# A mirrored four-way fold of a circular filter, with the first half row staged in PSUM and the gathers reordered

### What is the reference?

```python
xn = layernorm(x)                                    # 16384 tokens x 512
x1 = ifft(fft(xn) * filt).real                       # circular filter along the 512
bits = (sigmoid(x1 @ W_el + b_el) > 0.5)             # 24 bits a token
s = x1 + golay_correct(bits) @ W_le + b_le
probs = softmax(xn @ router_w.T)                     # 8 experts
topk_vals, topk_idx = top_k(probs, 2)
g = silu(sum over both of (xn @ expert[topk_idx] + probs_at) * topk_weight)
out = x + s * g
```

### What was edited?

The filter and the expert weights get a mirrored fold. The sums and the differences of the two half rows are both kept (`sides`), and each is folded once more with its right half read backwards, which gives four blocks of 128 columns. The filter becomes four blocks of 128 x 128, `cq_hi` and `cq_lo`, and its result is unfolded by two wider operations with a backward write. The expert weights' rows are reordered on the host by the same mirror and folded once more in the kernel. In the main stage ScalarE copies the first half of a gathered row to PSUM at the end of its step (`half_copy`), and VectorE reads it there; ScalarE copies the next gather index at the head of its step instead of the end; GpSimd gathers the information rows at the head of its step, after a wait for the gate of this tile, and the token rows where both were gathered before.

```diff
         raw2, uv2, o2, ysb2, s2, sg2 = (two(xb, U * E + 2 * E * i) for i in range(6))
-        yp2 = raw2[:, :, H:E]
+        sides, folded = (raw2[:, i].rearrange("p (s h) -> p s h", s=2) for i in range(2))
         z2, g2 = (two(arena, 2 * E * i) for i in range(2))
         t2 = two(spare, 4 * E)
...
@@ -514,13 +514,17 @@
 
                 w = raw[:, e % LH]
                 pool.wait_ge(ld_w[e % LH], 16 * (e // LH + 1))
-                G.tensor_tensor(diff[:, DIFF_AT[e]], w[:, 0:CH], w[:, CH:C], ALU.subtract).then_inc(wdiff_ready, 1)
+                d = diff[:, DIFF_AT[e]]
+                G.tensor_tensor(d, w[:, 0::2], w[:, 1::2], ALU.add).then_inc(wadd_ready, 1)
+                pool.wait_ge(norm_ready, e + 1)
+                G.tensor_tensor(w[:, 1::2], w[:, 0::2], w[:, 1::2], ALU.subtract).then_inc(wdiff_ready, 1)
+                pool.wait_ge(wadd_ready, 1)
+                G.tensor_tensor(quart[:, e, 0], d[:, 0], d[:, 1], ALU.add)
+                G.tensor_tensor(quart[:, e, 1], d[:, 0], d[:, 1], ALU.subtract).then_inc(wadd_ready, 1)
                 pool.wait_ge(wdiff_ready, 1)
-                pool.wait_ge(norm_ready, e + 1)
-                G.tensor_tensor(w[:, 0:CH], w[:, 0:CH], w[:, CH:C], ALU.add).then_inc(wadd_ready, 1)
-                pool.wait_ge(wadd_ready, 1)
-                G.tensor_tensor(quart[:, e, 0], w[:, 0], w[:, 1], ALU.add)
-                G.tensor_tensor(quart[:, e, 1], w[:, 0], w[:, 1], ALU.subtract).then_inc(pool_halves, 1)
+                pool.wait_ge(wadd_ready, 2)
+                G.tensor_tensor(d[:, 0], w[:, 1], w[:, 3], ALU.add)
+                G.tensor_tensor(d[:, 1], w[:, 1], w[:, 3], ALU.subtract).then_inc(pool_halves, 1)
 
             def scatter(i, buf):
...
@@ -554,11 +556,15 @@
                 pool.wait_ge(info_stored[b], 16 * (R // 2))
 
 
-            def gather(k):
+            def gather_rows(k):
 
                 tokens = bass.IndirectOffsetOnAxis(ap=gidx[:, k:k + 1], axis=0)
                 pool.indirect_dma_start(out=x2[:, k], out_offset=None, in_=x_rows, in_offset=tokens,
                                         bounds_check=N - 1, oob_is_err=False).then_inc(ld_x2[k], 16)
+
+            def gather_info(k):
+
+                tokens = bass.IndirectOffsetOnAxis(ap=gidx[:, k:k + 1], axis=0)
                 pool.indirect_dma_start(out=inf2[:, k], out_offset=None, in_=info_dram, in_offset=tokens,
                                         bounds_check=N - 1, oob_is_err=False).then_inc(ld_x2[k], 16)
 
@@ -567,6 +573,10 @@
                                         in_=o2[:, k % 2], in_offset=None,
                                         bounds_check=N - 1, oob_is_err=False).then_inc(stored[k % 2], 16)
 
+            def gather(k):
+                gather_rows(k)
+                gather_info(k)
+
             def extra_gather(n):
 
                 pool.wait_ge(gidx_ready, n + U + 1)
@@ -576,17 +586,20 @@
 
             def step(i, k, last=False, single=False):
                 m, j, b = (i - XR) * U + k, i * U + k, k % 2
+                if not last:
+                    pool.wait_ge(gidx_ready, j + U + 1)
+                    pool.wait_ge(g_ready, m + 1)
+                    pool.sem_inc(g_seen, 1)
+                    gather_info(k)
                 pool.wait_ge(sg_ready, m + 1)
                 if not (first_main(i) and k < 2):
                     pool.wait_ge(stored[b], 16 * ((i - XR) * (U // 2) + k // 2))
                 G.tensor_tensor(o2[:, b], sg2[:, b], x2[:, k], ALU.add).then_inc(o_ready, 1)
                 pool.wait_ge(sidx_ready, m + 1)
-                if not last:
-                    pool.wait_ge(gidx_ready, j + U + 1)
                 pool.wait_ge(o_ready, m + 1)
                 pool.sem_inc(o_seen, 1)
                 if not last:
-                    gather(k)
+                    gather_rows(k)
                 scatter_out(k)
             for k in range(1, U):
                 pool.wait_ge(gidx_ready, k + 1)
...
@@ -739,6 +749,12 @@
                 after(act, x_scaled, n - U + 1)
                 nc.scalar.activation(cab[:, k, 0:1], inf2[:, k, c:c + 1], ACT.Copy, scale=tq[:, 7, n:n + 1]).then_inc(coef_ready, 1)
 
+            def half_copy(i, k):
+                n = i * U + k
+                act.wait_ge(ld_x2[k], landed(i, k))
+                act.wait_ge(uv_ready, n - 1)
+                nc.scalar.activation(psum[:, 0, k % 2 * H:(k % 2 + 1) * H], x2[:, k, 0:H], ACT.Copy).then_inc(half_in, 1)
+
             def main_coef(i, k):
 
...
@@ -776,6 +792,8 @@
 
             def step(i, k, last=False, single=False):
                 m, b = (i - XR) * U + k, k % 2
+                if not last:
+                    gather_index(i + 1, k)
                 if single:
                     act.wait_ge(coef_picked, 2 * m + 1)
                     act.wait_ge(z_ready, m - 1)
@@ -786,7 +804,7 @@
                 act.wait_ge(y_done, m + 1)
                 if not (first_main(i) and k < 2):
                     act.wait_ge(s_ready, m - 1)
-                nc.scalar.activation(ysb2[:, b, Q:E], psum[:, 2 + b, Q:E], ACT.Copy, scale=1.0 / (XS * CS)).then_inc(y_copied, 1)
+                nc.scalar.activation(ysb2[:, b, 0:H], psum[:, 2 + b, H:E], ACT.Copy, scale=1.0 / (XS * CS)).then_inc(y_copied, 1)
                 act.wait_ge(z_ready, m + 1)
                 if not (first_main(i) and k < 2):
                     act.wait_ge(sg_ready, m - 1)
@@ -797,8 +815,8 @@
                 if not first_main(i):
                     act.wait_ge(stored[b], 16 * ((i - XR - 1) * (U // 2) + k // 2 + 1))
                 nc.scalar.activation(sidx[:, k:k + 1], tile_tok[:, bass.ds(i * U + k, 1)], ACT.Copy).then_inc(sidx_ready, 1)
-                if not last:
-                    gather_index(i + 1, k)
+                if not (last and k + 3 >= U):
+                    half_copy(*at(i, k, 3))
             act.wait_ge(tiles_ready, 1)
             act.sem_inc(gidx_ready, 1)
...
@@ -924,15 +945,6 @@
             V.tensor_copy(wle3[0:32], wlh[0:32])
             V.tensor_copy(wle3[32:64], wlm[32:64])
             V.tensor_tensor(wle3[64:96], wlr[64:96], wlm[64:96], ALU.subtract).then_inc(wle_ready, 1)
-
-            dve.wait_ge(c_copied, 1)
-            V.tensor_tensor(cqf[:, 0], cf[:, 0, 0, 0:Q], cf[:, 0, 0, Q:H], ALU.add)
-            link(V.tensor_tensor(cqf[:, 1], cf[:, 0, 0, 0:Q], cf[:, 0, 0, Q:H], ALU.subtract))
-            link(V.tensor_scalar(cq_hi[:, :, :], cqf, 0.5, None, ALU.mult))
-            V.scalar_tensor_tensor(cq_lo[:, :, :], cqf, 0.5, cq_hi[:, :, :], ALU.mult, ALU.subtract).then_inc(c_lo_ready, 1)
-            dve.wait_ge(c_copied, 2)
-            V.tensor_tensor(c_lo[:, :, :], psum[:, 7].rearrange("p (k h) -> p k h", k=CH), c_hi[:, :, :],
-                            ALU.subtract).then_inc(c_lo_ready, 1)
 
             V.tensor_copy(nbefore[:, :], nbefore_c)
             V.tensor_copy(iota_h[:, :], iota_c)
...
@@ -949,14 +961,19 @@
             V.tensor_tensor(wcat[:, :, 0:NL], wcat[:, :, 0:NL], psum[:, 4, 0:NL].unsqueeze(1).broadcast_to([P, C, NL]),
                             ALU.subtract).then_inc(wcat_ready, 1)
 
+            dve.wait_ge(c_copied, 2)
+            V.tensor_tensor(cqf[:, 0:2], cf[:, :, 0, 0:Q], cf[:, :, 0, H - 1:Q - 1:-1], ALU.add)
+            link(V.tensor_tensor(cqf[:, 2:C], cf[:, :, 0, 0:Q], cf[:, :, 0, H - 1:Q - 1:-1], ALU.subtract))
+            link(V.tensor_scalar(cq_hi[:, :, :], cqf, 0.5, None, ALU.mult))
+            V.scalar_tensor_tensor(cq_lo[:, :, :], cqf, 0.5, cq_hi[:, :, :], ALU.mult, ALU.subtract).then_inc(c_lo_ready, 1)
+
...
@@ -1109,11 +1126,14 @@
             def halves(e):
                 w = raw[:, e % LH]
                 dve.wait_ge(ld_w[e % LH], 16 * (e // LH + 1))
-                link(V.tensor_tensor(diff[:, DIFF_AT[e]], w[:, 0:CH], w[:, CH:C], ALU.subtract))
+                d = diff[:, DIFF_AT[e]]
+                V.tensor_tensor(d, w[:, 0::2], w[:, 1::2], ALU.add)
                 dve.wait_ge(norm_ready, e + 1)
-                link(V.tensor_tensor(w[:, 0:CH], w[:, 0:CH], w[:, CH:C], ALU.add))
-                V.tensor_tensor(quart[:, e, 0], w[:, 0], w[:, 1], ALU.add)
-                V.tensor_tensor(quart[:, e, 1], w[:, 0], w[:, 1], ALU.subtract).then_inc(wpm_ready, 1)
+                link(V.tensor_tensor(w[:, 1::2], w[:, 0::2], w[:, 1::2], ALU.subtract))
+                V.tensor_tensor(quart[:, e, 0], d[:, 0], d[:, 1], ALU.add)
+                link(V.tensor_tensor(quart[:, e, 1], d[:, 0], d[:, 1], ALU.subtract))
+                V.tensor_tensor(d[:, 0], w[:, 1], w[:, 3], ALU.add)
+                V.tensor_tensor(d[:, 1], w[:, 1], w[:, 3], ALU.subtract).then_inc(wpm_ready, 1)
 
             def step1(i, k, last):
                 following = NONE if last else tiles_of(i + 1, 0)
...
@@ -1261,11 +1281,18 @@
                 after(dve, hi_ready, n - 1)
                 if extra(i) or first_main(i):
                     after(dve, split_ready, n - 1)
```

(70 more changed lines are left out.)

### What does the profiler show before the change?

The page is one execution under the profiler, slowest core; times in us unless marked ns, Lnnn a source line. Parts: engine busy times, 40 slices in busy tenths (PEclk is TensorE's granted clock), DMA queues, the critical chain, the costliest instruction groups (busy, mean ns, idle before and its releaser), DMA issues. The chain is left out here.

```text
span 1213.6 us, 27062 instructions
## 1 busy us (share of the span) xinstructions
PE 1138.5 (94%) x6310; PEld 613.3 (51%) x6311; DVE 1039.4 (86%) x2368; ACT 641.5 (53%) x1531; POOL 811.2 (67%) x715
## 2 busy tenths in 40 slices
PE   5999898667999999999999999999999999999996
PEld 4555555333454455554555555555555555555553
DVE  6799999977886889899888888888888888888874
ACT  4466656466784434434555545554555455555543
POOL 1226656846783777777777777777777777777774
PEclk9999999878999999999999999999999999999998
DMA  8656756013555776667455455555545554554552
GB/s 324 228 202 219 222 177 182 18 34 103 166 170 150 169 173 172 158 177 164 120 129 137 121 127 138 128 129 129 136 122 132 133 127 130 129 132 125 130 134 76
DMA packets 205774, 178.17 MB, mean 147 GB/s; under 512 B 164671, under 2 KB 171247, under 8 KB 201634
## 3 DMA queue, kind: packets, MB, share of 16 engines
q1 hardware_dynamic: 170258, 98.61, 32.1%
q0 software_dynamic: 31248, 76.95, 21.7%
q10 hardware_dynamic: 4224, 2.10, 0.6%
HBM read 94.83 MB, written 45.02 MB: 115 GB/s over the span
## 5 line engine op out<-in xcount | busy, mean ns | idle before, releaser
L1481 PE MATMUL banks<-w_hi,arena 128*128 (+1 forms) x1076 | 409.1, 380 | 6.0 <-DMA arena<-arena 4.3
L1483 PE MATMUL banks<-w_hi,arena 128*128 (+1 forms) x1076 | 408.7, 380 | 0.0
L1482 PE MATMUL banks<-w_lo,arena 128*128 (+1 forms) x1076 | 408.7, 380 | 0.0
L560 POOL DMA_INDIRECT xbuf<-in_L_attn_x,gidx x155 | 175.9, 1135 | 139.9 <-POOL xbuf L582 88.8
L733 ACT ACTIVATE arena<-xbuf,inf 128x512 f16<-128x512 f32 x141 | 101.8, 722 | 279.8 <-DVE xbuf L1268 279.8
L562 POOL DMA_INDIRECT inf<-token_info,gidx x155 | 192.9, 1245 | 52.3 <-issue 51.0
L582 POOL TENSOR_TENSOR xbuf<-xbuf 128x512 f32<-128x512 f32 x128 | 167.2, 1306 | 39.8 <-DVE xbuf L1325 34.3
L1264 DVE TENSOR_TENSOR xbuf<-xbuf 128x256 f32<-128x256 f32 x155 | 148.4, 957 | 50.8 <-DMA inf<-token_info,gidx 43.9
L531 POOL DMA_INDIRECT pair_tokens<-tok,slot x112 | 110.9, 990 | 98.1 <-DVE slot L1107 65.8
L1481 PEld LDWEIGHTS banks<-w_hi,arena 128*128 128x128 f16 x1076 | 105.3, 98 | 128.6 <-issue 16.6
L566 POOL DMA_INDIRECT out<-xbuf,sidx x128 | 142.7, 1115 | 41.3 <-issue 40.7
(11 more groups left out here) (322 smaller groups left out, 1877.2 us busy)
## 6 DMA issues: line engine op xcount, KB each, us to landing
xbuf<-in_L_attn_x SPq DMA_DIRECT2D x32, 1024.0 KB, 6.0
arena<-in_L_ffn_expert_weights SPq DMA_DIRECT2D x8, 1024.0 KB, 9.6
arena<-extra_sums SPq DMA_DIRECT2D x30, 256.0 KB, 2.7
extra_sums<-arena SPq DMA_DIRECT2D x28, 256.0 KB, 2.5
xbuf<-in_L_attn_x,gidx POOLq DMA_INDIRECT x155
inf<-token_info,gidx POOLq DMA_INDIRECT x155
token_info<-info ACTq DMA_DIRECT2D x8, 256.0 KB, 5.9
arena<-arena SPq DMA_TRANSPOSE x128
```

Of the source, the lines that this page charges most:

```text
L560: pool.indirect_dma_start(out=x2[:, k], out_offset=None, in_=x_rows, in_offset=tokens, bounds_check=N - 1, oob_is_err=False).then_inc(ld_x ...
L1481: mm(ps, hi[:, c], wh, start=(c == 0), stop=False)
L1482: mm(ps, hi[:, c], wl, start=False, stop=False)
L1483: end = mm(ps, lo[:, c], wh, start=False, stop=(c == C - 1))
```

### What were the times without the change?

| what | value |
|---|---|
| median of three runs | 1216.6 us |
| profiled execution: own time, span | 1215.48 us, 1213.6 us |
| busy share of the span: PE, DVE, ACT, POOL | 94%, 86%, 53%, 67% |
| from 100 to 200 us: PE, DVE, POOL busy, us of 100 | 91.24, 98.27, 60.74 |
| from 600 to 800 us: PE, DVE, ACT, POOL busy, us of 200 | 199.75, 172.75, 103.90, 150.16 |
| granted TensorE clock, 300 to 1200 us, share of full speed | 1.00 |

### Did it help?

The kernel now needs 1.2% less time.

The changed kernel took 1200.9 us, the median of four runs (1199.92 to 1203.71), beside 1216.2 us for the kernel before on the same chip (four runs, the three named above among them): a ratio of 0.9879, with a 95% interval from 0.9856 to 0.9901. Its profiled execution has a span of 1198.5 us, 15.1 us less than before.

| stretch of the profiled execution | before | after | difference |
|---|---|---|---|
| start to the first of the 128 additions | 385.98 us | 399.08 us | +13.1 |
| first to last addition | 820.55 us | 792.39 us | -28.2 |
| last addition to the end | 7.0 us | 7.0 us | 0 |

The account below looks back on a forecast made before the run. TensorE was taken to pace the main stage, with GpSimd's 6.34 us loop nearly binding and VectorE pacing the first stage. 1216.6 - 15 (main stage) + 5 (first stage) gave about 1206 us, range 1180 to 1225.

Parts of the forecast that it names:

- 15 us saved in the main stage: Main stage: tile stops near 6.27 us instead of about 6.4, some 0.1 us a tile, 15 us in all.
- 5 us lost ahead of it: First stage: deeper fold of seven experts adds 10 us of VectorE work, of which 5 us is charged.
- The main cause: Main stage: TensorE sets the pace; six filter matmuls cut to 128 columns save 0.3 us a tile, about 40 us.
- GpSimd's loop as a fixed floor: Main stage: GpSimd's operations, 4.81 us, plus idle times sum to 6.34 us; the reorder does not shorten the loop.
- a passing word: Main stage: GpSimd's addition perhaps a little quicker once VectorE reads its first operand from PSUM; no separate size.
- the added fold: First stage, VectorE: two operations of about 0.7 us added to each of seven experts, 7 x 1.4 = 10 us.
- the filter's preparation gives little back: First stage: the shorter filter preparation gives little back; no size given.
- VectorE's load: Main stage: VectorE grows by four short operations' worth a tile, staying below TensorE's pace from 172.75 of 200 us busy.

### Why the prediction came close: two mis-sized terms with opposite signs

- **The time.** Forecast 1206 us from 15 us saved in the main stage and 5 us lost ahead of it; measured 1200.9 us from 28 saved and 13 lost. Both terms were mis-sized; the error of one covered most of that of the other, so it is luck that the sum came this close.
- **The main cause held.** TensorE set the pace of the main stage, and half-width filter matmuls took its tile from 6.44 to 6.15 us: 0.29 us, as the starts of the matmuls had given (0.3). Over 127 tiles that is 37 us, of which 28.2 came off. The filter cut alone, put into the old kernel, gave 1197.4 us. That kernel leaves out columns of the filter's result; the mirrored fold that makes the cut right, and the rest of the change, gained nothing on balance.
- **The step that failed: GpSimd's loop as a fixed floor.** The forecast added the mean lengths of GpSimd's four operations a tile and the idle times in front of them to 6.34 us, took the sum as fixed, and so let the tile stop near 6.27 us. With only the filter cut, the tile did stop at 6.25 us, with GpSimd occupied throughout. But the sum was not fixed: in the changed kernel the four fell from 4.81 to 4.54 us with the same work, and the tile to 6.14 us. An indirect transfer that starts while VectorE runs an operation with two SBUF operands waits until that is nearly over (1.02 us undisturbed, 1.42 us with 0.54 us of the operation left), so the mean lengths held waiting. This waiting was not the only thing that stopped the tile at 6.25 us: with the filter cut and the VectorE operation behind the longest transfer shortened, that transfer went from 1.31 to 1.01 us, GpSimd waited 0.2 us a tile for VectorE, and the tile stayed at 6.30 us. What held it there stays open.
- **What let the tile fall below 6.25 us** is the first half read from PSUM together with the new order of the gathers; the share of each is not fully separated. With the copy and the deeper fold, but the gathers in their old order, the tile was 6.19 us, and with the new order 6.14 us. The forecast gave the copy a passing word. It is needed: without it the changed kernel took 1259.0 us, with a tile of 6.59 us, because GpSimd's addition then holds up VectorE's first folds (1.94 against 0.90 us for the first two, 0.8 us a tile over the whole fold). The Trainium skill, page "SBUF — State Buffer", section "Who interferes with whom", says that a VectorE instruction with two SBUF inputs contends with a GpSimd instruction that reads SBUF and that one with at most one, outside its two-port modes, does not. The trace agrees: of two equal operations with two SBUF inputs the one beside the addition took 1.37 us and the one behind it 0.41 us, and with one input in PSUM the two took 0.48 and 0.41 us beside it. Whether the filter cut and the copy together would do without the reorder and the deeper fold was not tried.
- **Where the other 9 of the 37 us went.** TensorE's waits for transposed tiles grew from 2.3 to 12.8 us, mostly behind pauses of 2 to 3.5 us that GpSimd makes every 35 tiles. The quicker TensorE waits at pauses that it hardly felt before, and the new order of the gathers made three of the four longer, from 2.0 to 3.5 us. What causes the pauses stays open.
- **The first stage, charged 5 us, cost 13.** The forecast sized the added fold about right (1.4 us an expert; measured 1.22 us a round) but charged only half of it. VectorE is busy 98% there, so nearly all of it counts: leaving the fold out saved 7.3 us. It also said that the filter's preparation gives little back; it cost instead, since it moved to where GpSimd adds: 7.1 us for operations that take 1.9 us undisturbed, with the first statistics 6.8 us later. Moving it away, or holding GpSimd back, saved nothing in the time, though (1200.6 and 1201.3 us): GpSimd's additions then lay across VectorE's own fold, and the 3.6 us left of the gain are no more than what the last two rounds vary by between executions of one kernel.
- **VectorE's load** was expected to grow by four short operations a tile and to stay below TensorE's pace. It stayed below, but did not grow: 171.7 of 200 us busy after, 172.75 before. The unfold's wider operations grew from 0.57 to 0.83 us a tile, and the fold of the rows shrank from 2.48 to 2.00 us, since its first two operations no longer wait for GpSimd.

### What carries over to other kernels?

A loop's sum of mean durations is a floor only if none of them holds waiting; look at the shortest execution of each operation (1.02 us for transfers whose mean was 1.27) before adding means. A shorter loop need not shorten the tile: with 0.3 us off its longest transfer it stayed at 6.30 us. Where GpSimd and VectorE both work from SBUF, move one operand of the VectorE operation beside a GpSimd addition to PSUM, and look at what each moved operation will stand beside: 1.9 us of work became 7.1 us by its place alone. Where one engine is 98% busy, as VectorE in this first stage, charge added work there in full.

### What did the runs show of the hardware?

How long GpSimd took over an indirect transfer depended on VectorE. The timeline of all engines, only VectorE and GpSimd shown, of the changed kernel and of the one with the filter cut alone:

```profile
801.70 0.75 DVE L1335 SCALAR_TENSOR_TENSOR arena<-banks,cab,xT 128x512 f32<-128x512 f32 x1
801.82 1.02 POOL L562 DMA_INDIRECT xbuf<-in_L_attn_x,gidx  x1 [0.88 <-issue]
802.37 0.74 DVE L1301 SCALAR_TENSOR_TENSOR arena<-xbuf,inf,arena 128x512 f16<-128x512 f32 x1
...
808.54 0.74 DVE L1301 SCALAR_TENSOR_TENSOR arena<-xbuf,inf,arena 128x512 f16<-128x512 f32 x1
808.99 1.20 POOL L572 DMA_INDIRECT out<-xbuf,sidx  x1 [0.30 <-issue]
```

```profile
830.88 0.75 DVE L1274 SCALAR_TENSOR_TENSOR arena<-xbuf,inf,arena 128x512 f16<-128x512 f32 x1 [0.33 <-ACT arena L733]
831.09 1.42 POOL L562 DMA_INDIRECT inf<-token_info,gidx  x1 [0.30 <-issue]
```

L1301 and L1274 have two operands in SBUF. A transfer that starts 0.29 us before such an operation's end (808.54 + 0.74 - 808.99) takes 1.20 us, and one 0.54 us before it takes 1.42. Over 760 to 930 us of the changed kernel, 82 transfers started: 41 with at most 0.12 us left of such an operation, or with none running, took 1.01 to 1.02 us; 34 with 0.23 to 0.31 us left took 1.12 to 1.21 us, and 7 with 0.35 to 0.41 us left took 1.25 to 1.31 us. Of the 41, 14 started with 0.30 to 0.66 us left of an operation that reads one operand from PSUM, as the one at 801.82 beside L1335, and were not longer for it. Nor did an operation that began later, during the transfer, lengthen it: L1301 started at 802.37.

The Trainium skill, page "SBUF — State Buffer", section "Who interferes with whom", infers that a `tensor_tensor`, with its two SBUF inputs, does not hold up such transfers. Here it did, at the transfer's start: 21 transfers that started with 0.23 to 0.26 us left of a TENSOR_TENSOR of VectorE (L1348) took 1.12 to 1.15 us.
